# Context keys of the third layer's attention: beside the hidden products of the 24 experts, not beside their output products

**Trace summary.** The page is one execution under the profiler, slowest core; times in us unless marked ns, Lnnn a source line. Parts: engine busy times, 40 slices in busy tenths (PEclk is TensorE's granted clock), DMA queues, the critical chain, the costliest instruction groups (busy, mean ns, idle before and its releaser), DMA issues. The chain is left out here.

```text
span 2483.3 us, 39377 instructions
## 1 busy us (share of the span) xinstructions
PE 2009.6 (81%) x14383; PEld 1413.2 (57%) x14383; DVE 1547.4 (62%) x3706; ACT 1121.1 (45%) x2221; POOL 987.4 (40%) x886
## 2 busy tenths in 40 slices
PE   5887789799999976852694788879589788879998
PEld 3666579666666754320674456556367566654443
DVE  6997412467777754568254785511398588966775
ACT  4886434244444432134241566423144467654443
POOL 3553245344433214755544752073476300112332
PEclk9997899899999988965897787889699899999999
DMA  3001478300000024988773100243231100002221
GB/s 109 2 2 27 159 212 222 95 14 12 11 11 10 1 65 159 379 265 297 235 217 96 30 16 1 96 128 90 69 112 59 39 2 2 2 36 73 77 77 47
DMA packets 127190, 220.52 MB, mean 89 GB/s; under 512 B 19782, under 2 KB 65776, under 8 KB 122426
## 3 DMA queue, kind: packets, MB, share of 16 engines
q1 hardware_dynamic: 103132, 155.77, 19.0%
q0 software_dynamic: 23872, 62.29, 9.1%
HBM read 153.05 MB, written 64.95 MB: 88 GB/s over the span
## 5 line engine op out<-in xcount | busy, mean ns | idle before, releaser
L389 POOL TENSOR_TENSOR L1x_soft<-L1x_soft,L1x_rinv 128x616 f32<-128x616 f32 x64 | 77.8, 1215 | 211.4 <-DVE L1x_rinv L318 211.2
L2055 ACT ACTIVATE L3f_hT<-banks,L3f_b 128x512 f32<-128x512 f32 x128 | 87.9, 687 | 137.5 <-PE banks L2074 130.7
L2565 POOL DMA_INDIRECT L0e_rows<-xn_rows,L0f_token_of x78 | 77.9, 999 | 110.8 <-issue 61.0
L2000 DVE TENSOR_TENSOR L3f_hT<-L3f_hT,L3f_spread 128x512 f32<-128x512 f32 x128 | 99.7, 802 | 35.1 <-ACT L3f_hT L2055 32.7
L2087 PE MATMUL banks<-L3f_hT,L3f_w 128*128 128x512 f32 x256 | 121.4, 598 | 0.0
L2074 PE MATMUL banks<-L3f_xT,L3f_w 128*128 128x512 f32 x256 | 120.1, 593 | 0.6 <-PEq L664 0.6
L2881 ACT ACTIVATE L0e_hT<-banks,L0e_w 128x256 f32<-128x256 f32 x156 | 69.2, 473 | 101.0 <-PE banks L2924 101.0
L821 POOL TENSOR_TENSOR L0x_soft<-L0x_soft,L0x_rinv 128x1232 f32<-128x1232 f32 x32 | 71.9, 2248 | 100.4 <-DVE L0x_rinv L746 100.4
L3241 POOL DMA_INDIRECT L1o_hid<-mixed,L1f_token_of x72 | 72.4, 1006 | 83.5 <-PE banks L3275 45.4
L2565 POOL DMA_INDIRECT L1h_rows<-xn_rows,L1f_token_of x72 | 71.9, 998 | 68.5 <-POOLq L2318 46.9
L2897 DVE TENSOR_TENSOR L0e_y<-banks,L0e_w 128x256 f32<-128x256 f32 x39 | 16.5, 424 | 126.5 <-PE banks L2933 126.5
(11 more groups left out here) (596 smaller groups left out, 5915.4 us busy)
## 6 DMA issues: line engine op xcount, KB each, us to landing
hidden<-L1h_hid SPq DMA_DIRECT2D x24, 768.0 KB, 8.9
L0e_w<-in_L0f_w SPq DMA_DIRECT2D x39, 320.0 KB, 3.8
L0e_w<-in_L0f_w SPq DMA_DIRECT2D x39, 258.0 KB, 3.4
mixed<-L1m_out SPq DMA_DIRECT2D x32, 256.0 KB, 4.3
L3f_spread<-L3f_gates SPq DMA_DIRECT2D x8, 1024.0 KB, 7.6
L3x_keys<-L_keys SPq DMA_DIRECT2D x6, 1232.0 KB
xn_rows<-L1f_xn_all SPq DMA_DIRECT2D x3, 2048.0 KB, 8.7
L1h_w<-in_L1f_w SPq DMA_DIRECT2D x24, 256.0 KB, 6.0
```

What stands on the lines that cost most here:

```text
L389: pool.tensor_tensor(tile, tile, rinv[n % 2][:, :].unsqueeze(2).to_broadcast([P, U, NK]), ALU.mult).then_inc(probs_ready, 1)
L2000: dve.tensor_tensor(tile, tile, spread[t % 2][:, e, :], ALU.mult).then_inc(weighed, 1)
L2055: act.activation(hT[m % 3][:, c, :], hid_bank[(FC * m + c) % 4][:, :], ACT.Relu, bias=b1[:, FC * e + c:FC * e + c + 1]).then_inc(hid_out, 1)
L2565: return pool.indirect_dma_start(out, None, net.xn_rows[:, :], bass.IndirectOffsetOnAxis(routed.token_of[:, tile:tile + 1], 0), bounds_che ...
```

**Timings so far.**

- median of 3 runs: 2487.35 us (2484.97 to 2493.17)
- span of the profiled execution: 2483.3 us
- PE busy over the span: 2009.6 us (81%)
- DVE busy over the span: 1547.4 us (62%)
- hidden experts, first transposes to last addition: 969.3 to 1067.3 us
- mix: 1071.4 to 1180 us
- output experts, first gather to last addition: 1180.6 to 1329.5 us

**Computes.**

```python
def _L1_ffn_ref(x, Wg, W1, b1, W2, b2, ln_hid_w, ln_hid_b, ln_out_w, ln_out_b):
    def moe_apply(x, combine, dispatch, W, b):
        disp = jnp.einsum('sec,sd->ecd', dispatch, x)        # rows gathered per expert
        h = jnp.einsum('ecd,edf->ecf', disp, W) + b[:, None, :]
        return jnp.einsum('sec,ecf->sf', combine, h)         # two experts' rows, weighted
    def per_group(xf, lw, lb):
        combine, dispatch = top2_dispatch(xf, Wg, C)
        h = moe_apply(xf, combine, dispatch, W1, b1)         # 128 -> 512
        h = layer_norm(h, lw, lb)
        h = jax.nn.relu(h)
        return moe_apply(h, combine, dispatch, W2, b2)       # 512 -> 128
    ...
    return layer_norm(out + x, ln_out_w, ln_out_b)

def _L2_xattn_ref(x, latents, mask, ...):                    # x: the context, 32 x 77 x 96
    xn = layernorm(x, ln_x_g, ln_x_b)
    ...
    kv = jnp.concatenate([xn @ Wkv.T, ln @ Wlkv.T], axis=1)
    k, v = (kv[..., :INNER], kv[..., INNER:])
    ...
    kn = rmsnorm(k, kn_g)                                    # per head of 64
```

**Modification.** The context keys move from the output experts to the hidden experts. The device loops of the hidden experts are written out over the 24 experts, their products go round four banks instead of six, and the transposes use banks 4 and 5, so that banks 6 and 7 are free for `ContextKeys`. Each product waits for DVE's addition of the product four before it; the bank is released one by one and not per expert. The 14 weight tiles are now loaded at the start of the hidden experts: SP issues the loads of experts 0 and 1, then the context (`L2c_tok`, 924 KB), the mask and the 14 tiles, then the loads of experts 2 and 3. DVE, ACT and PE wait for these tiles once, where they first use one. Some tiles of earlier layers (`w0`, `w1`, `gate1`, `routed0`) are given back before this stage, which frees memory on the chip; no instruction is made of that.

```diff
@@ ContextKeys
     def sp(self, sp):
         sp.dma_start(self.tok[:, :, :], self.t["ctx_tok"]).then_inc(self.loaded, 16)
         sp.dma_start(self.mask8[:, :], self.t["mask"]).then_inc(self.loaded, 16)
+        for dst_ap, src in self.latent.loads:
+            sp.dma_start(dst_ap, src).then_inc(self.weights_loaded, 16)
+
+    def wait_weights(self, eng):
+        eng.wait_ge(self.weights_loaded, 16 * len(self.latent.loads))
...
@@ hidden_experts
-        hid_bank, turn_bank = net.banks[0:6], net.banks[6:8]
+        hid_bank, turn_bank = net.banks[0:H], net.banks[4:6]
...
+            for e in range(2):
+                load(e)
+            beside.sp(sp)
+            for e in range(2, N):
+                load(e)
+            for e in range(E):
+                sp.wait_ge(hid_out, Q * (e + 1))
+                sp.dma_start(outs[e, :, :, :], hid[e % N][:, :, :]).then_inc(stored[e % N], 16)
+                if e + N < E:
+                    load(e + N)
...
+            for e in range(E):
+                act.wait_ge(xT_ps, e + 1)
+                if e >= 2:
+                    act.wait_ge(hid_ready, Q * (e - 1))
+                act.copy(xT[e % 2][:, :], turn_bank[e % 2][:, 0:Q * P]).then_inc(xT_ready, 1)
+                beside.act(act, e)
...
+                for q in range(Q):
+                    k = e * Q + q
+                    dve.wait_ge(hid_ready, k + 1)
+                    dve.tensor_tensor(hid[e % N][:, q, :], hid_bank[k % H][:, :], b1[e % N][:, :], ALU.add).then_inc(hid_out, 1)
+                beside.dve(dve, e)
...
+            def hidden(e):
+                pe.wait_ge(xT_ready, e + 1)
+                pe.wait_ge(loaded[e % N], 32 * (e // N + 1))
                 for q in range(Q):
+                    k = e * Q + q
+                    if k >= H:
+                        pe.wait_ge(hid_out, k - H + 1)
+                    pe.matmul(hid_bank[k % H][:, :], xT[e % 2][:, q * P:(q + 1) * P], w1[e % N][:, :],
+                              start=True, stop=True).then_inc(hid_ready, 1)
...
+            turn(0)
+            for e in range(E):
+                if e + 1 < E:
+                    turn(e + 1)
+                hidden(e)
+                beside.pe(pe, e)
@@ mix_hidden
-            for dst_ap, src in later:
-                sp.dma_start(dst_ap, src).then_inc(later_loaded, 16)
@@ output_experts
-        beside = ContextKeys(nc, net, ctx, latent, t)
...
-            beside.sp(sp)
...
-                beside.act(act, e)
...
-                beside.dve(dve, e)
...
-                beside.pe(pe, e)
```

More of the change, by code:

```diff
@@ L2968, in hidden_experts @@
         hid = [sb(f"hid{i}", [P, Q, FF]) for i in range(N)]
-        hid_bank, turn_bank = net.banks[0:6], net.banks[6:8]
-        loaded, stored, taken, gathered = ([sem(f"{n}{i}") for i in range(N)] for n in ("loaded", "stored", "taken", "gathered"))
-        xT_ps, xT_ready, hid_ready = (sem(n) for n in ("xT_ps", "xT_ready", "hid_ready"))
+        hid_bank, turn_bank = net.banks[0:H], net.banks[4:6]
+        loaded, stored, gathered = ([sem(f"{n}{i}") for i in range(N)] for n in ("loaded", "stored", "gathered"))
+        xT_ps, xT_ready, hid_ready, hid_out = (sem(n) for n in ("xT_ps", "xT_ready", "hid_ready", "hid_out"))
         outs = rows_dram[0:SLOTS_1, :].rearrange("(e q p) f -> e p q f", p=P, q=Q)
+        beside = ContextKeys(nc, net, ctx, latent, t)
         block = ctx.enter_context(nc.Block())
@@ L3007, in _ @@
         def _(act):
-            with act.Fori(0, E // N) as i:
-                for n in range(N):
-                    act.wait_ge(xT_ps, i * N + n + 1)
-                    act.copy(xT[n % 2][:, :], turn_bank[n % 2][:, 0:Q * P]).then_inc(xT_ready, 1)
+            for e in range(E):
[4 more added lines that the diff above has]
+                beside.act(act, e)
@@ L3013, in _ @@
         @block.vector
         def _(dve):
-            with dve.Fori(0, E // N) as i:
-                for n in range(N):
-                    dve.wait_ge(stored[n], i * 16)
-                    for q in range(Q):
-                        dve.wait_ge(hid_ready, (i * N + n) * Q + q + 1)
-                        last = dve.tensor_tensor(hid[n][:, q, :], hid_bank[n % 2 * Q + q][:, :], b1[n][:, :], ALU.add)
-                    last.then_inc(taken[n], 1)
+            for e in range(E):
+                dve.wait_ge(loaded[e % N], 32 * (e // N + 1))
+                if e >= N:
+                    dve.wait_ge(stored[e % N], e // N * 16)
+                for q in range(Q):
[3 more added lines that the diff above has]
+                beside.dve(dve, e)
@@ L3024, in _, with turn @@
         @block.tensor
         def _(pe):
-            def turn(i, n):
-                pe.wait_ge(gathered[n], 48 * (i + 1))
+            def turn(e):
+                pe.wait_ge(gathered[e % N], 48 * (e // N + 1))
+                if e >= 2:
+                    pe.wait_ge(xT_ready, e - 1)
                 for q in range(Q):
-                    last = pe.transpose(turn_bank[n % 2][:, q * P:(q + 1) * P], rows[n][:, q, :], net.ident[:, :])
+                    last = pe.transpose(turn_bank[e % 2][:, q * P:(q + 1) * P], rows[e % N][:, q, :], net.ident[:, :])
@@ L3039, in hidden @@
                               start=True, stop=True).then_inc(hid_ready, 1)
-            with pe.Fori(0, E // N) as i:
-                turn(i, 0)
-                for n in range(N):
-                    if n + 1 < N:
-                        turn(i, n + 1)
-                    hidden(i, n)
-def mix_hidden(nc, net, gain_dram, offset_dram, routed, rows_dram, mixed_dram, later, beside):
+            turn(0)
+            for e in range(E):
+                if e + 1 < E:
+                    turn(e + 1)
+                hidden(e)
+                beside.pe(pe, e)
@@ L3054, in mix_hidden @@
+def mix_hidden(nc, net, gain_dram, offset_dram, routed, rows_dram, mixed_dram, beside):
     FF, G, M, W = 512, 7, 6, 4
@@ L3097, in _ @@
                 sp.wait_ge(written[i], NBATCH // W * 16)
-            sp.wait_ge(later_loaded, 16 * len(later))
         @block.gpsimd
@@ L3220, in load @@
                 sp.dma_start(b2[e % N][:, :], b2_dram[e:e + 1, :].to_broadcast([P, P])).then_inc(loaded[e % N], 16)
-            for e in range(2):
-                load(e)
-            beside.sp(sp)
-            for e in range(2, N):
+            for e in range(N):
                 load(e)
@@ L3379, in build @@
         with ExitStack() as part:
-            routed = Routed(nc, part, "L1f", SLOTS_1 // P)
-            routed0 = Routed(nc, part, "L0f", 2 * TILES_0, routed.xn, TILES_0)
+            routed0 = Routed(nc, passing, "L0f", 2 * TILES_0, routed.xn, TILES_0)
             with ExitStack() as inner:
```

59 lines of the change are left out of this document (27 added, 32 removed).

**Effect.** The edit saved 1.1% of the run time.

The changed kernel takes **2456.85 us** in the median of 4 runs (2455.36 to 2459.94), the kernel before 2486.76 us in the median of 4. The ratio is 0.9889, with a 95% interval of 0.9871 to 0.9908: 23 to 32 us faster. The forecast was 2465.0 in a range of 2454 to 2478. The profiled execution of the changed kernel has a span of 2453.6 us and a time of 2455.36, so a run lies 1.8 us above its span.

What follows compares the result with a forecast made beforehand. PE was taken to bound the output experts, gathers and transfers the hidden experts. -29.7 - 2.5 - 0.5 + 10.4 = -22.3 us on a 2483.3 span gave 2461.0, with 4.05 for the median 2465.0 (range 2454 to 2478).

Steps and rivals of the forecast that it cites:

- Output experts, what goes: Output experts: without the context work, 4.15 us per expert instead of 5.44, over 23: -29.7 us (-14.7 to -32.9).
- rival 2: Output experts fall to their gathers at 4.6 us per expert: 10 less gained, total -12, 2475 us; chance 0.15.
- rival 3: DVE sets the hidden experts' pace and gathers the output experts' pace: total -5, 2482 us; chance 0.05.
- Output experts, start: First gather to PE's start: the context's transfer, 4.1 us at 232 GB/s, leaves: -2.5 us (0 to -4.1).
- Hidden experts, start: First gather shares DMA with the context: +1 us (0 to 4.1); idle DMA room takes the delayed weight loads.
- Hidden experts, pace: Hidden experts: PE at 2.90 us per expert plus insertions, 10.0 per pair against POOL's 7.8; stage end +10.4 us.
- Rival 1: DVE becomes the pace of the hidden experts: +7 us more, total -15, 2472 us; chance 0.12.
- 4 (better, -31 in the sum): Output experts at 4.01 us per expert and cheaper insertions in the hidden experts: -31, 2456 us; chance 0.06.
- 5 (rows' waits stay): Hidden experts pay the whole 32.9 us because waits for rows stay, so nothing is saved; chance 0.03.
- 6: Hidden experts: four banks are no cushion, PE stands during DVE's 48.5 us of context work: +26, 2514 us; chance 0.03.
- rival 7: Hidden experts: DVE's 48.5 us of moved work stops POOL's gathers: total +14, 2502 us; chance 0.01.
- Mix: Mix stage: 14 weight loads leave SP ahead of its first result write, ACT's first gather wait shrinks: -0.5 us (0 to -2).

Runs made afterwards that it cites:

- its repeat: The changed kernel as it is, measured once more with more rounds: 2456.87 us, ratio 0.9877 to the kernel before.
- three banks: The changed kernel with three PSUM banks for the hidden products instead of four: 2457.1 us, ratio 0.9882.
- memory alone: The kernel before with only the change's order of memory allocations (earlier layers' tiles given back ahead of the hidden experts): 2487.77 us, ratio 0.9995.
- written out alone: The kernel before with only the hidden experts written out instead of device loops, six banks, context left in the output experts: 2484.14 us, ratio 0.9993.
- copy first: The changed kernel with ACT's copy of the next expert's turned rows ahead of the context's pieces: 2454.55 us (ratio 0.9871), once more 2445.70 us (0.9836).

**Why the prediction held.**

Point by point, for the two profiled executions; "like" are the change, its repeat and three banks (mean), against before, memory alone and written out alone (mean).

| term | forecast | measured | like |
|---|---|---|---|
| hidden, start (gather to PE) | +1 | +3.9 | +4.0 |
| hidden, PE to last addition | +9.4 | +10.3 | +11.8 |
| mix | -0.5 | +2.7 | +0.1 |
| output, start (gather to PE) | -2.5 | -5.8 | -6.2 |
| output, 24 additions | -29.7 | -32.3 | -33.7 |
| output, PE to first addition | 0 | -0.4 | -0.3 |
| three stages | -22.3 | -21.6 | -24.3 |

**Output experts, what goes.** The mechanism held, and so did 4.01 us per expert as the pace without insertions (4.03 in the change, 3.99 and 3.97 in its repeat and with three banks, just under what I had called the lower bound); the 4.15 that I took between 4.01 and 4.8 was too careful by 0.12, or 2.6 us in 23. PE waits for gathered rows 1.6 us in all behind the start, 29.3 less 27.7 in the waits of the output stage (us in total, times, longest):

```profile
PE banks L3284 <- DMA L1o_hid<-mixed,L1f_token_of: 29.3, 4, 27.7
```

The DMA share was a poor witness: it stands at 1.02 and 345 GB/s in the middle, above the 0.97 and 301 on which I rested, and the pace holds. That is also what fells rival 2, and rival 3 with it.

**Output experts, start.** The step that failed is "they were not all ahead of the first expert's rows, so -2.5 (0 to -4.1)". It was -5.8, outside its own bounds, and PE started 9.0 us after the first gather, not 12 to 14. The context loaded again costs 4.9 us on 77 partitions and 2.6 on 128, where 4.1 by bytes at 232 GB/s was taken as the worst. So neither the whole rate nor a part of the bytes was the right measure: the shape counts. What the load costs when it is put back, 4.9 us, is most of the 5.8 to 6.2; the rest, about 1 us, no run explains. The Trainium skill, "DMA: Bandwidth & Descriptors", section "Why a DMA increments its semaphore by 16 and not by 1", gives 11 engines of 16 for 77 partitions, and its estimate in the prediction was 5.9 us at both places. The measured -5.8 and +3.9 lie nearer to it than my -2.5 and +1. By that rule the two shapes would stand as 16 to 11, or 1.45; they stand as 4.9 to 2.6, so the runs bear out its direction and not its size.

**Hidden experts, start.** "+1 us" was +3.9, just under its upper bound. The term that was mis-sized is "The first gather shares DMA with the context: +1 us". The idle stretch from 968 to 976 takes the 14 weight tiles, as no wait for them appears, and the DMA share in it rises from 0.26 to 0.91; but the context is issued at 958.00, 1.1 us behind the first gather, and that gather's rows pay for it: with the context held back until the rows of experts 0 and 1 are there, the start is 6.1 us. The two errors at the starts have opposite signs and the same cause, and cancel to within 0.4 us. The other terms' errors cancel as well (+0.9, +3.2, -2.6 and -0.4 us in the two profiled executions, the +3.2 of the mix being spread alone): that the stages' sum was met within 0.7 us is luck in part, and in the mean of three profiles it is off by 2.0.

**Hidden experts, pace.** "10.0 us per pair" measured 9.84, and "108 us" measured 108.3. The price of 4.2 us per pair, carried from the output experts, measured 9.84 - 2 x 2.90 = 4.0. Its parts came as they were meant: context products 1.72 and transposes 0.54, and for the rest, 1.8, the late copies of ACT. That the price could be carried over is no luck: in a pair of output experts before, PE waited for ACT 0.77 us and

```profile
1253.89 1.14 PE L3275 MATMUL banks<-ident,L1o_hid 128*128 128x128 f32 x8 [0.46 <-ACT L1o_hT L3251]
```

and in the pair of hidden experts it waits 0.78 and 0.46. The low bound of +2.4, with ACT's second wait saved, didn't come by itself, because ACT held the copy behind the context's pieces; with the copy first, the segment is only 3.0 and 1.0 us longer than before. Of what was to be seen in the profile, the granted clock came near (0.97 over the stage for 0.91, and 1.00 in the middle), and "DMA in the middle well below 1.0" did not: the GB/s fell from 406 to 325, the share only from 1.05 to 0.98.

**DVE.** I gave DVE 10.4 us per full pair and PE 10.0, and called them close. DVE needs 9.42. The step that failed is the addition of durations: three additions of 0.69 each take 1.79 us and not 2.07 in a row, as the next starts before the last is done. That is 0.56 of the missing 0.94; 0.14 more is the same error at the end of the two groups of pieces, counted to 1249.92 and 1255.47 instead of to the next start, and 0.24 is a scaling of the lengths (77x8) that took 0.39 us there and takes 0.15 here. Rival 1 is not in this kernel; it appears as soon as ACT's wait is taken away. The Trainium skill, "Perfetto Trace Analysis", section "Optimizing Scalar/DVE Operations", says that a profiled instruction shows more than the engine's own busy time, because its last part overlaps the next instruction; the trace agrees, with 0.60 us from start to start beside 0.68 shown.

**The other rivals.** 4 (better, -31 in the sum) came in the output experts alone. 5 (rows' waits stay) is excluded: PE's transposes wait for rows once. 6 did not come at four banks or at three; PE's waits for DVE need two. 7 (DVE stops the gathers) does not decide anything, but it is not nothing. The gathers that are long stand beside certain instructions of DVE. From POOL's timeline of the hidden experts:

```profile
977.87 2.13 POOL L2579 DMA_INDIRECT L1h_rows<-xn_rows,L1f_token_of  x1 [0.30 <-issue]
...
1005.03 1.65 POOL L2579 DMA_INDIRECT L1h_rows<-xn_rows,L1f_token_of  x1 [0.30 <-issue]
...
1053.46 1.51 POOL L2579 DMA_INDIRECT L1h_rows<-xn_rows,L1f_token_of  x1 [1.76 <-PE banks L3046]
```

and from DVE's:

```profile
977.71 1.42 DVE L1164 TENSOR_SCALAR L_mask_row<-L2c_mask 1x2464 f32<-1x2464 uint8 x1
...
1005.12 0.68 DVE L1204 TENSOR_TENSOR x<-x,L_offset 128x512 f32<-128x512 f32 x1
...
1053.42 0.68 DVE L1204 TENSOR_TENSOR x<-x,L_offset 128x512 f32<-128x512 f32 x1
```

The first gather takes 1.13 us more than the median beside the conversion of the mask, the others 0.65 and 0.51 us more beside the addition to x, each about the rest of DVE's instruction. All seven long gathers behind the stage's first stand beside one of the two. Both of these read and write memory outside PSUM; beside the bias additions alone, which read PSUM, a gather takes 0.99 to 1.00. But being outside PSUM is not enough: six gathers beside the scaling of the keys (L1212, 77x512, both operands outside PSUM) take 0.99 to 1.00 too, and one of six in copy first takes 1.49. The Trainium skill, "SBUF — State Buffer", section "Who interferes with whom", says that VectorE in its 2-port modes holds GpSimd off for a whole instruction, and counts tensor_scalar, which the conversion is, among those that can enter them; a tensor_tensor such as the addition to x has no 2-port mode by that section, but contends with what GpSimd reads when both of its inputs are in SBUF. The long gathers are in keeping with the two rules, the six beside L1212 are not in keeping with the second, and no run here takes the overlap away to show a cause. The price of rival 7 is what failed: it put all 48.5 us of DVE's context work on the gathers, and the whole excess is 72 x (1.040 - 0.997) = 3.1 us, with 1.040 the mean of the stage's 72 gathers. POOL, which waits 10.2 us for PE, has room for that.

**Mix.** The first item did come sooner, as the earlier trace rows has an answer in

```profile
1088.43 0.72 ACT L3136 ACTIVATE L1m_mixed<-L1m_got,L1f_gate 128x512 f32<-128x512 f32 x1 [2.40 <-DMA L1m_got<-hidden,L1f_slot_read]
```

which starts 9.7 us after the last hidden addition instead of 11.8. But the stage ends no sooner: 113.2 to 116.0 us with the change and 113.2 to 115.7 without.

**What stays open.** The timed runs say 30 us (2486.76 to 2456.85; 2486.73 to 2456.87), the stages 24.3 in the mean of three profiles on each side. The rest of the program takes 2109.2 us on average in the three profiles without the move and 2108.0 in the eleven with it, single ones between 2100.4 and 2115.7. The spans of the three profiled executions on each side differ by 25.0 us in the mean (2483.8 to 2458.8), 24.3 of it in the stages. So the profiles place what they saw of the gain; the 5 us by which the timed runs say more are within the spread of single executions and can be neither given to a place nor denied. Against its own execution the forecast of the span, 2461.0, was 7.4 us high, and 8.1 us of that execution's gain lie outside the three stages; the stages themselves were met within 0.7, as said above in part by luck. The forecast median, 2465.0, was 8.1 us high.

**What to carry to other kernels.**

Price moved work by what it costs in the neighbouring stage with its waits, and check the receiving engine by start-to-start times and not by durations added up. When work is inserted behind a step that others wait for, ask for each engine whether that step could come first: here one copy moved ahead of the inserted work gave 8 us in the stages, a third of what the change itself gave. The transfer at the start of a stage was paid once in whichever stage held it here (6.2 us less in one, 4.0 more in the other), and other places within the same stage saved nothing; its shape over the partitions mattered as well as its bytes.

**What the runs showed of the hardware.**

- A plain transfer of 946 kB at the start of a stage held PE's first work on gathered rows back by 4.9 us on 77 partitions and by 2.6 on 128 (one profile each; 7.8 to 9.0 us from gather to PE without it).
- The DMA share says little of what can still be moved: it stood at 1.05 with 406 GB/s where PE waited for rows, and at 0.98 with 325 and 1.02 with 345 GB/s in the changed kernel, where it waited 0.2 us at most.
- A gather on POOL grew from 1.00 to 1.5 and up to 2.1 us beside two DVE instructions that touch no PSUM (a conversion of 1x2464, an addition of 128x512), and stayed at 1.00 beside the additions out of PSUM and, in the same trace, beside a product of 77x512 outside it.
- The latent attention, the same instructions in every kernel here, took between 274.7 and 288.4 us in 14 single executions.
